# Attention: GpSimd's blocks in strips, VectorE's in sets of three, one accumulator bank, blocks weighed one by one

## The edit

GpSimd's eight blocks are cut into six strips of 1536, 1536, 1024, 1536, 1536 and 1024 score columns, each scored and exponentiated at once in three PSUM banks. Of the blocks 3, 6, 16 and 19 a strip can hold one half (512 columns), and GpSimd multiplies such a half by itself. VectorE's 18 blocks go in six sets of three. TensorE's order is now a list by steps, one step for each of VectorE's 18 blocks: score one of VectorE's blocks, weigh one of them (six steps behind), weigh one half of a GpSimd block (two of the four column groups), and at every third step score a strip. The ring of sets has three slots, and there is one accumulator bank, copied out after the unit's sixth add.

```diff
-FINISH_AT = 9
+LAST_WEIGHED, FINISH_AFTER = (21, 22, 22), 5
 ...
-SETS = ((1, 2), (4, 5), (7, 8), (10, 11, 12), (14, 15), (17, 18), (20, 21), (23, 24, 25))
-RING = 4
+SETS = ((1, 2, 4), (5, 7, 8), (10, 11, 12), (14, 15, 17), (18, 20, 21), (23, 24, 25))
+RING = 3
+STRIPS = tuple(strip for b in (POOL_BLOCKS[0:4], POOL_BLOCKS[4:8]) for strip in (
+    ((b[0], 0, 2), (b[1], 0, 1)), ((b[1], 1, 2), (b[2], 0, 2)), ((b[3], 0, 2),)))
+SCORE_AHEAD, WEIGH_LAG, STRIP_WEIGH_LAG, STRIP_AHEAD = 2, 6, 8, -1
 ...
+        sets, slots, strips, strip_slots = SETS, RING, STRIPS, RING
+    dve_blocks = [j for js in sets for j in js]
+    dve_rank = {j: n for n, j in enumerate(dve_blocks)}
+    pieces = [(m, piece) for m, strip in enumerate(strips) for piece in strip]
 ...
-    def weighed_at(k):
 ...
-        return k + pool_lag if by_pool[j] else b * BLOCKS + sets[set_of[j]][-1] + set_lag
 ...
-    def scored_at(k):
-        return k - (pool_ahead if by_pool[k % BLOCKS] else dve_ahead)
 ...
+    items = []
+    for n, js in enumerate(sets):
+        for i, j in enumerate(js):
+            items.append((dve_rank[j] - SCORE_AHEAD, 0, "score", n, i))
+            at = dve_rank[j] + WEIGH_LAG if n_strips else dve_rank[js[-1]]
+            if n_strips and n == n_sets - 1:
+                at = LAST_WEIGHED[i]
+            items.append((at, 1, "weigh", n, i))
+    for m in range(n_strips):
+        items.append((3 * m - STRIP_AHEAD, 3, "score strip", m, 0))
+        for i in range(len(halves_of(m))):
+            at = 3 * m + STRIP_WEIGH_LAG + i if m < n_strips - 1 else LAST_WEIGHED[-1]
+            items.append((at, 2, "weigh strip", m, i))
+    items.sort()
+    steps, finish_after = n_dve, FINISH_AFTER if n_strips else 0
+    def covers(item):
+        return (0, 1, 2, 3) if item[2] == "weigh" else tuple(2 * halves_of(item[3])[item[4]][1] + g for g in range(2))
+    weighs = [item for item in items if item[2].startswith("weigh")]
+    first_weighed = [next(item for item in weighs if g in covers(item)) for g in range(4)]
+    last_weighed = [next(item for item in reversed(weighs) if g in covers(item)) for g in range(4)]
+    turns = [[(of, item) for of in range(-2, 4) for item in items if of * steps + item[0] == at]
+             for at in range(-SCORE_AHEAD, 4 * steps)]
+    before_first, in_turn, left = (turns[0:SCORE_AHEAD], turns[SCORE_AHEAD:2 * steps + SCORE_AHEAD],
+                                   turns[2 * steps + SCORE_AHEAD:])
+    for at in in_turn:
+        at.sort(key=lambda entry: (entry[1][1], entry[0]))
 ...
-        acc = [ps[:, BANK * (6 + b):BANK * (6 + b) + SHARE] for b in range(2)]
+        acc = ps[:, BANK * 7:BANK * 7 + SHARE]
+        strip_at = 2 * BANK * DVE_SLOTS
 ...
         @block.tensor
+            def half_scores(p, b, j, h, at):
                 several = many(chunk_of[p]) > 1
 ...
+                row, width = (LOWER if h else 0), (SHARE if several else BANK)
+                for n in range(1 + several):
+                    ins = nc.tensor.matmul(ps[:, at + width * n:at + width * (n + 1)],
+                                           keys[p][b][n][row:row + SCORE_ROWS, P * j:P * (j + 1)].bitcast(F32R),
+                                           q_tile[b][row:row + SCORE_ROWS, width * n:width * (n + 1)].bitcast(F32R),
+                                           start=True, stop=True)
+                return ins
+            def scores(n, i, of, p, unit, pair, begun):
+                b, j = of % 2, sets[n][i]
+                rank = dve_rank[j]
+                if rank == 0:
                     for sem in loaded[b]:
                         pe.wait_ge(sem, loads_to(p, pair + of // 2, b))
 ...
+                if begun or of or rank >= DVE_SLOTS:
+                    pe.wait_ge(added, (unit + of) * n_dve + (rank + 1 - DVE_SLOTS))
+                at = 2 * BANK * (rank % DVE_SLOTS)
+                half_scores(p, b, j, 1, at + BANK)
+                half_scores(p, b, j, 0, at).then_inc(scores_ready[False], 1)
+            def strip_scores(m, of, p, unit, begun):
+                if begun or of or m:
+                    pe.wait_ge(scores_exped, (unit + of) * n_strips + m)
+                for i, (j, h) in enumerate(halves_of(m)):
+                    ins = half_scores(p, of % 2, j, h, strip_at + BANK * i)
+                ins.then_inc(scores_ready[True], 1)
+            def weigh(item, of, p, unit, pair):
+                b, (_, _, what, n, i) = of % 2, item
+                if what == "weigh":
+                    j = sets[n][i]
+                    pe.wait_ge(sums_exped, (unit + of) * n_sets + (n + 1))
                 else:
 ...
+                    j, _ = halves_of(n)[i]
+                    pe.wait_ge(multiplied, (unit + of) * n_pieces + (piece_of(n, j) + 1))
+                if item == weighs[0]:
                     pe.wait_ge(v_loaded[b], (pair + of // 2 + 1) * LOAD)
-                    pe.wait_ge(acc_read, unit + of)
 ...
+                    pe.wait_ge(acc_read, unit + of + 1)
+                for at, g in enumerate(covers(item)):
+                    of_g = block_sums(b, n, i) if what == "weigh" else strip(b, n)[:, BANK * i:BANK * (i + 1)]
+                    ins = nc.tensor.matmul(acc[32 * g:32 * g + VG, :],
+                                           v_tile[b][0:rows_of[j], 3 - g if many(chunk_of[p]) > 1 else 0, j, :],
+                                           of_g[0:rows_of[j], SHARE * at:SHARE * (at + 1)],
+                                           start=item == first_weighed[g], stop=item == last_weighed[g],
+                                           skip_group_check=True)
+                if item == weighs[-1]:
                     ins.then_inc(batch_summed, 1)
 ...
         @block.scalar
+                for b in range(2):
+                    for n in range(n_sets):
+                        if n < n_strips:
+                            act.wait_ge(scores_ready[True], unit * n_strips + (n + 1))
+                            nc.scalar.activation(strip(b, n), ps[:, strip_at:strip_at + BANK * len(halves_of(n))],
+                                                 ACT.Exp, scale=SCALE).then_inc(scores_exped, 1)
+                        act.wait_ge(added, unit * n_dve + (dve_rank[sets[n][-1]] + 1))
+                        nc.scalar.activation(sums(b, n), sums(b, n), ACT.Exp, scale=2.0).then_inc(sums_exped, 1)
 ...
         @block.gpsimd
+                for b in range(2):
+                    at = 0
+                    for n, (m, (j, begin, end)) in enumerate(pieces):
+                        if n == 0 or pieces[n - 1][0] != m:
+                            at = 0
+                            pool.wait_ge(scores_exped, (pair * 2 + b) * n_strips + (m + 1))
+                        if first and b == 0 and begin == 0:
                             pool.wait_ge(ring.loaded[j], ring.ready(p, True))
 ...
+                        probs = strip(b, m)[:, at:at + BANK * (end - begin)]
+                        nc.gpsimd.tensor_tensor(beside(p, probs), beside(p, probs), adj_of(p, j, begin, end),
                                                 ALU.mult).then_inc(multiplied, 1)
 ...
+                        at += BANK * (end - begin)
 ...
         @block.vector
-                v.tensor_copy(o_tile[b][:, :], acc[b]).then_inc(acc_read, 1)
+                v.tensor_copy(o_tile[b][:, :], acc).then_inc(acc_read, 1)
 
             def add(p, pair, first):
 ...
+                for b in range(2):
                     unit = pair * 2 + b
 ...
-                    if j == FINISH_AT:
 ...
+                    for n in range(n_sets):
+                        for i, j in enumerate(sets[n]):
+                            if first and b == 0:
+                                dve.wait_ge(ring.loaded[j], ring.ready(p, n_strips > 0))
+                            dve.wait_ge(scores_ready[False], unit * n_dve + (dve_rank[j] + 1))
+                            v.scalar_tensor_tensor(
+                                out=beside(p, block_sums(b, n, i)), in0=beside(p, score(j)), scalar=SCALE / 2,
+                                in1=adj_of(p, j), op0=ALU.mult, op1=ALU.add).then_inc(added, 1)
+                            if dve_rank[j] == finish_after:
+                                finish(1 - b, unit)
+            v.memset(ps[:, BANK * 7:], 1.0).then_inc(cleared, 1)
```

More of the change, by code:

```diff
@@ L1064, in attention_phase @@
     name = f"a{len(pool_blocks)}_"
-    units = 2 * BLOCKS
     by_pool = [j in pool_blocks for j in range(BLOCKS)]
[L1067 to L1070, removed]
     rows_of = [P] * (BLOCKS - 1) + [LAST]
-    if n_pool:
-        sets, slots, pool_slots = SETS, RING, 4
-        dve_ahead, pool_ahead, set_lag, pool_lag = 4, 1, 5, 7
-    else:
-        sets, slots, pool_slots = [(j, j + 1) for j in range(0, BLOCKS, 2)], 2, 0
-        dve_ahead, pool_ahead, set_lag, pool_lag = 2, 0, 0, 0
@@ L1081, in attention_phase @@
-    n_sets = len(sets)
-    set_of = {j: n for n, js in enumerate(sets) for j in js}
```

(157 more changed lines are left out.)

## What the kernel has to compute

```python
q = (x @ Wq.T).reshape(d, n, h)          # d = 128, n = 3327, h = 8
k = (x @ Wk.T).reshape(d, n, h)
v = (x @ Wv.T).reshape(d, n, h)
a = jnp.einsum('dnh,dmh->dnm', q, k) * scale
a = a + spatial_encoding + edge_encoding # both are adj here
a = jax.nn.softmax(a, axis=2)
out = jnp.einsum('dnm,dmh->dnh', a, v)
```

## Baseline

| | before |
|---|---|
| time, median of 3 runs | 10956.49 us |
| span of the profiled execution | 10952.8 us |
| ACT busy in 6000 to 6100 us | 100.00 of 100 us |
| PE busy in 6000 to 6100 us, granted clock | 93.34 us, 1.00 |
| DVE busy in 6000 to 6100 us | 92.85 us |
| POOL busy in 6000 to 6100 us | 82.20 us |
| L1478 DVE add, 7488 of them (18 a unit) | mean 1220 ns |
| L1450 POOL multiply, 3328 (8 a unit) | mean 2400 ns |
| L1389 PE weigh on VectorE's blocks, 59904 (8 a block) | mean 380 ns |
| L1368 PE scores, 21632 (2 a block) | mean 445 ns |
| L1873 PE fp32 matmul, up to 128x512, in another layer | mean 569 ns |

### Its profile

One profiled execution on the slowest core, in us unless ns is written; L12 is line 12 of the kernel. 1 busy time (PEld: TensorE's weight loads), 2 busy tenths in 40 slices (PEclk: granted clock), 3 DMA queues, 4 the chain that ended last, 5 costly groups with the idle time before them and its releaser, 6 DMA issues. The chain is left out here.

```text
span 10952.8 us, 304753 instructions
## 1 busy us (share of the span) xinstructions
PE 9956.1 (91%) x115286; PEld 4490.5 (41%) x115286; DVE 9798.3 (89%) x9356; ACT 10341.8 (94%) x7220; POOL 8001.8 (73%) x3346
## 2 busy tenths in 40 slices
PE   7769999999999999999999999999999999999988
PEld 7334333333333344333333333343333333333384
DVE  6679999999999989999999999989999999999958
ACT  6679999999999999999999999999999999999916
POOL 0058888888888878888888888878888888888800
PEclk9989999999999999999999999999999999999999
DMA  9985333333333374333333333374333333333265
GB/s 403 295 194 92 48 50 50 47 50 50 48 49 50 48 122 84 48 50 49 47 50 50 48 50 50 48 131 73 50 50 47 50 50 48 49 50 49 44 209 181
DMA packets 445505, 890.12 MB, mean 81 GB/s; under 512 B 87927, under 2 KB 368126, under 8 KB 400414
## 3 DMA queue, kind: packets, MB, share of 16 engines
q1 hardware_dynamic: 445324, 887.59, 41.1%
HBM read 731.39 MB, written 155.64 MB: 81 GB/s over the span
## 5 line engine op out<-in xcount | busy, mean ns | idle before, releaser
L1478 DVE SCALAR_TENSOR_TENSOR a_probs<-ps,adj_ring 128x1024 f32<-128x1024 f32 x7488 | 8854.9, 1220 | 716.6 <-PE ps L1368 627.7
L1450 POOL TENSOR_TENSOR a_pool_probs<-a_pool_probs,adj_ring 128x1024 f32<-128x1024 f32 x3328 | 7985.8, 2400 | 1806.0 <-ACT a_pool_probs L1436 1806.0
L1439 ACT ACTIVATE a_probs<-a_probs 128x2048 f32<-128x2048 f32 (+1 forms) x3328 | 8713.7, 2618 | 1.8 <-DVE a_probs L1478 1.4
L1436 ACT ACTIVATE a_pool_probs<-ps 128x1024 f32<-128x1024 f32 x3328 | 5020.2, 1508 | 39.2 <-PE ps L1368 39.1
L1368 PE MATMUL ps<-a_q,a_k 34*128 34x512 f32 (+1 forms) x21632 | 4082.4, 445 | 761.2 <-ACT a_pool_probs L1436 614.6
L1389 PE MATMUL ps<-a_probs,a_v 128*9 128x256 f32 x59904 | 3851.8, 380 | 0.0
L1368 PEld LDWEIGHTS ps<-a_q,a_k 34*128 34x128 f32 x21632 | 1791.1, 184 | 3425.6 <-ACT a_pool_probs L1436 1635.6
L1389 PEld LDWEIGHTS ps<-a_probs,a_v 128*9 128x9 f32 x59904 | 1577.8, 91 | 1594.5 <-issue 192.0
L1389 PE MATMUL ps<-a_pool_probs,a_v 128*9 128x256 f32 x26624 | 2064.3, 382 | 1.5 <-POOL a_pool_probs L1450 1.5
L1389 PEld LDWEIGHTS ps<-a_pool_probs,a_v 128*9 128x9 f32 x26624 | 395.3, 88 | 972.8 <-issue 937.1
L727 POOL MEMSET v_rows<- 128x512 f32 x2 | 1.9, 1039 | 344.2 <-POOLq L101 344.2
(11 more groups left out here) (181 smaller groups left out, 2370.6 us busy)
## 6 DMA issues: line engine op xcount, KB each, us to landing
a_k<-k_parts SPq DMA_DIRECT2D x1664, 208.0 KB
a_q<-q_parts SPq DMA_DIRECT2D x3072, 16.0 KB
a_v<-v_ext SPq DMA_DIRECT2D x384, 117.0 KB, 2.1
adj_t<-tr SPq DMA_DIRECT2D x26, 1664.0 KB, 20.0
g2tile<-adj_t SPq DMA_DIRECT2D x26, 1664.0 KB, 7.0
nat<-in_adj SPq DMA_DIRECT2D x25, 1663.5 KB, 18.5
e_nat<-in_adj SPq DMA_DIRECT2D x25, 1663.5 KB, 7.0
adj_ring<-adj_t SPq DMA_DIRECT2D x54, 512.0 KB, 8.2
```

Of the source, the lines that this page charges most:

```text
L1436: nc.scalar.activation(probs(k), score(j), ACT.Exp, scale=SCALE).then_inc(scores_exped, 1)
L1439: nc.scalar.activation(sums_of(k), sums_of(k), ACT.Exp, scale=2.0).then_inc(sums_exped, 1)
L1450: nc.gpsimd.tensor_tensor(beside(p, probs(k)), beside(p, probs(k)), adj_of(p, j), ALU.mult).then_inc(multiplied, 1)
L1478: v.scalar_tensor_tensor(out=beside(p, probs(k)), in0=beside(p, score(j)), scalar=SCALE / 2, in1=adj_of(p, j), op0=ALU.mult, op1=ALU.add). ...
```

## Expected

TensorE was to become the bound: 17 steps of 1.40 us, halves and strips give about 25.7 us, with the accumulator wait 26 to 26.7 us a unit, 1080 to 1370 us more in all: 12150 us, range 11500 to 12500.

## Measured

The edit cost 15.7% of the run time.

The changed kernel takes 12667.3 us (median of four, 12665.7 to 12678.12) against 10956.06 us (median of four), 1711 us more. The recorded ratio is 1.1567, with a 95% interval of 1.1554 to 1.1581; the two medians divided give 1.1562. The forecast had the direction; 12150 us and a range to 12500 us were too low.

The account below looks back on a forecast made before the run.

Parts of the forecast that it names:

- ScalarE bounds the kernel before: Exponents before: ScalarE busy all of every 100 us; fewer, longer exponents save only 0.1 to 0.2 us a unit.
- A change between scoring and weighing: TensorE's order: each change to scoring and back costs some 0.3 us more; about 17 pairs a unit, ten before.
- Half a block takes 0.43 us like a whole one: TensorE's weighing: half a block, two column groups alone, takes a whole block's 0.43 us, making a step 1.40 us.
- TensorE stands about 1 us a unit: Turn of a unit: copy follows the last weighing, two adds of 1.2 us follow it; TensorE waits about 1 us.
- The sum of 26 to 26.7 us a unit: TensorE's whole unit: steps, halves and strips about 25.7 us, plus the accumulator wait; 2.6 to 3.3 us more than before.
- The way to the other side: TensorE's queue: half weighings overlap, changes hide, unit under 23.3 us, ScalarE stays the bound, 10910 us; faster given 0.17.

## Afterwards

### Why the time rose by a sixth, and why the forecast of 12150 us fell short

**The main cause.** Half of a GpSimd block, weighed with no other half beside it before the next scoring, takes TensorE as long as a whole one (0.54 us to the next scores, against 0.55), although it fills only two of four column groups. Weighing two halves at a time in different column groups, with the accumulator's copy one add later in both kernels, brought the time from 12297.46 to 11091.6 us: 1206 of the 1711 us. Without the later copy the same pairing took 2.9 us from the 27.22 us of a unit wherever TensorE's clock stayed at 1.00. What makes a half stand alone is the order by steps. In the kernel before, VectorE's blocks weighed one by one took 10954.72 us, and GpSimd's blocks in halves that mostly stood between the same two scorings took 10952.2 us, nothing either way against 10955. With both edits a scoring separated the halves of every block, and the kernel took 12145.06 us.

**The terms, added up.** Against the 12667.3 us: about 370 us go with the copy moved one add later (12297.46 us), 1206 us more with the halves in pairs (11091.6 us), and some 140 us stay. That is 1717 us against the 1711; the kernel before was 10950.25 us in the later series and 10956.06 in the first. The split holds for this sequence of edits: the pairs first, without the later copy, gave only 429 us (12238.17 us), because the clock fell.

Step by step:

- *ScalarE bounds the kernel before, and its fewer exponents can save 0.1 to 0.2 us a unit.* The bound was right: ScalarE was busy 100 of 100 us, and a TensorE order that filled TensorE's spare time left the time as it was. The saving never showed in the time. In the best variant, with the halves in pairs and the copy later, ScalarE's busy time was 23.2 us a unit (97.95% of 23.72), 0.2 less than before, as forecast; but it waited 0.5 us a unit for scores, and the unit took 23.72 us against 23.42.
- *A change between scoring and weighing costs about 0.3 us, and there are 17 pairs of them, not ten.* The steps came out as read: scores 0.43 us, scores to scores over one whole block 0.98 us. The Trainium skill, "TensorEngine Tiling (Array Packing)", Key Properties, says that changing the tiling mode drains TensorE; these rows agree, as scores (34 rows, 128 columns) begin 0.54 us after the last half block, where the next weighing begins after 0.43. Taken alone this cost nothing: with eight more changes a unit in the kernel before, TensorE's busy share rose from 93.0% to 99.6% and the time stayed.
- *Half a block takes 0.43 us like a whole one.* Right in the changed kernel, with 1.40 us a step forecast and measured, though 14 steps of a unit weigh a half and not 17. As a rule it was too wide: with both halves between the same two scorings they overlapped with whole blocks, and half, two whole blocks and half took the 1.43 us of three whole ones. It is the busiest column group between two scorings that counts.
- *TensorE stands about 1 us a unit for the single accumulator's copy.* It stood 0.77 us; moving the copy one add later took 0.58 us off the unit (27.22 to 26.64), 240 us.
- *The sum of 26 to 26.7 us a unit.* This step failed in its size: measured 27.22 us. TensorE's own work was 26.4 us (27.22 less the 0.77 it stood), against 25.7 forecast. The scoring was too small in it. The sum counted 17 scored blocks, some 7.1 us, and about 1.9 us for six strips at 0.2 to 0.4 us each; from start to start in the unit from 6002.01 to 6029.22 us, the 18 blocks took 7.9 us and the strips 2.3 us (four times 0.45 and twice 0.23). The weighings took 16.3 us against 16.7 in the sum. And 12150 us was taken from below the forecaster's own terms: 25.7 us and 1 us of wait are 26.7, or 12320 us. Of the 517 us missed, some 170 are this choice, 216 the 0.52 us a unit above 26.7, and 130 the clock.
- *TensorE's clock.* The forecast held it at 1.00 and had no term for it. This term, put at nothing, failed too. After TensorE's stand at the turn of a unit it fell at times to its lower level, 0.97 over 200 us where it did; 59 units took 28.8 or 30.3 us at 0.94 or 0.89, not 27.2 us. 1711 us less 416 x 3.80 us leaves 130 us. With the copy one add later and nothing else changed, 12297.46 - 10950.25 is 1347 us and 416 x 3.22 us is 1340, so almost nothing is left over, and the granted clock is 1.00. With halves in pairs and the copy where the change put it, the clock was at 0.90 and the time 12238 us; a second run took 12451 us.
- *The way to the other side: halves overlap with their neighbours, 10910 us.* The overlap exists, but not where scores follow each single half, and a unit of TensorE was 26.4 us.

Whether a second accumulator in a bank of its own would do better was not tried; the strips take the bank that it would need.

### What to carry to other kernels

Where small matmuls run side by side in column groups, count TensorE's time between two changes of shape by the busiest group: a half filled stretch costs as much as a full one, so put complementary pieces together. An engine with spare time hides a dearer order only as far as that time goes: eight more changes a unit took TensorE from 93.0% to 99.6% busy and cost nothing, and halves kept apart by scorings on top of them cost 1190 us. So compare the sum of all added work with the waits of that engine in a unit, not each change by itself. When a change leaves TensorE standing once in every unit, look at the granted clock as well: an order with 2.9 us a unit less work gained 429 us, and with the copy one add later as well it gained 1576.

### What the runs showed of the hardware that was not expected

- With the halves in pairs and the copy where the change put it, the granted clock fell from 1.00 to 0.55 over almost 7 us in a repeating pattern, although TensorE was busy 96.7% (967 of 1000 us) and never stood longer than 0.8 us from 6000 to 6936 us. It did so in 264 units of 27.3 us, just after the 0.79 us stand and two weighings without a half; 107 units of 24.3 us had the same order and the same stand, at 1.00. Moving the copy one add later brought the clock back to 1.00; the stand was then 0.54 us and came one weighed block later. Which of these decides was not separated.
- Matmuls of a later block can begin beside those of an earlier half block: 6003.50 us against 6003.47 us, in the kernel before with GpSimd's blocks in halves. That they took the column groups that were free is worked out from the time: half, two whole blocks and half took 1.43 us, as three whole ones. The Trainium skill, "TensorE: Matmul & The Clock Gate", Part 3, The mechanism, says that tiles in different positions of the array overlap; these rows agree, across two blocks.
